# Pooling 16x16 patches of an image with matmuls alone, instead of GpSimd, VectorE and matmuls

### Which function is being tuned?

```python
# x: (64, 12, 224, 224) float32; K = 16, n = 14
pooled = x.reshape(Bb, Cc, n, K, n, K).sum(axis=(3, 5))
out = jnp.einsum('bcij,ce->bije', pooled, channel_weights)   # (64, 196, 192)
...
h = _L0_tok_ref(x, L0_tok_channel_weights)
h = h + _L0_attn_ref(_layernorm(h, axis=-1), ...)
h = h + _L0_ffn_ref(_layernorm(h, axis=-1), ...)
```

### Which lines change?

The image keeps its size in SBUF, but partition p now holds channel p mod 6 of the half and pixel row p div 6 (before: channel p div 16, row p mod 16), and there are two image buffers, each with its own semaphore; the load of an image is released by the pooling matmuls of the image two before it. The sums on GpSimd and VectorE are gone. TensorE sums rows and pixels alike: 16 matmuls for each half of the channels, one for each pixel w of the patch row, all accumulating in the same PSUM bank; each reads 196 fp32 values per partition that lie 16 values (64 bytes) apart. The loop body holds two iterations, for the two buffers.

```diff
     "vec": """
-... 5o 4k 2n 1w 0q 1z 0p 3w 2o 3z
+... 5o 4k 2n 1w 1z 0p 3w 2o 3z
     "pool": """
-2r 2v 5r 5v 4r 4v 0q0 0q1 1h 0q2 1y 3x 3y
+2r 2v 5r 5v 4r 4v 1h 1y 3x 3y
...
-        x_rows = sb("x_rows", [ROWS, 2 * TOK, PATCH])
-        x_half = sb("x_half", [ROWS, 2 * TOK, PATCH // 2])
-        x_quarter = sb("x_quarter", [ROWS, 2 * TOK, PATCH // 4])
-        row_sums = sb("row_sums", [ROWS, 2, TOK])
+        x_rows = [sb(f"x_rows{k}", [ROWS, 2, TOK, PATCH]) for k in range(2)]
...
-            def load_x(b):
+            def load_x(b, slot):
                 for c in range(CHAN):
-                    dst = x_rows[(c % CG) * PATCH:(c % CG + 1) * PATCH, (c // CG) * TOK:(c // CG + 1) * TOK, :]
-                    sp.dma_start(dst.rearrange("p (i j) w -> p i (j w)", i=GRID),
-                                 x_dram[b, c]).then_inc(x_loaded, 16)
+                    dst = x_rows[slot][c % CG:ROWS:CG, c // CG].rearrange("p (i j) w -> p i (j w)", i=GRID)
+                    sp.dma_start(dst, x_dram[b, c]).then_inc(x_loaded[slot], 16)
...
-                if name == "0q":
-                    sp.wait_ge(x_halved, 2 * b)
-                    load_x(b)
+                if name == "0q" and not (isinstance(b, int) and b + 1 >= BATCH):
+                    sp.wait_ge(pooled_raw, b)
+                    load_x(b + 1, 1 - odd)
...
-                    pe.wait_ge(rows_summed, b + 1)
+                    pe.wait_ge(x_loaded[odd], 96 * b + (96 if odd else 192))
                     t_banks[1].take(pe, i, [(pooled_split, 1, 1, 0)])
                     for c in range(2):
-                        mm = nc.tensor.matmul(bank(T1)[:, 0:TOK], pool_sel[:, c], row_sums[:, c],
-                                              start=c == 0, stop=c == 1)
+                        for w in range(PATCH):
+                            mm = nc.tensor.matmul(bank(T1)[:, 0:TOK], pool_sel[:, c], x_rows[odd][:, c, :, w],
+                                                  start=c == 0 and w == 0, stop=c == 1 and w == PATCH - 1)
                     mm.then_inc(pooled_raw, 1)
...
-            def sum_rows(b):
-
-                dve.wait_ge(x_quartered, b + 1)
-                dve.wait_ge(pooled_raw, b)
-                nc.vector.tensor_reduce(row_sums[:].rearrange("p c t -> p (c t)"), x_quarter[:], X, ALU.add
-                                        ).then_inc(rows_summed, 1)
```

More of the change, by code:

```diff
@@ L76 @@
     "vec": """
-2t1 2t3 2t5 4t1 1s 4t3 1f 4t5 3l 5n 4b0 4b1 4b2 3g 4b3 4b4 4b5 5o 4k 2n 1w 0q 1z 0p 3w 2o 3z
+2t1 2t3 2t5 4t1 1s 4t3 1f 4t5 3l 5n 4b0 4b1 4b2 3g 4b3 4b4 4b5 5o 4k 2n 1w 1z 0p 3w 2o 3z
 """.split(),
     "pool": """
-2r 2v 5r 5v 4r 4v 0q0 0q1 1h 0q2 1y 3x 3y
+2r 2v 5r 5v 4r 4v 1h 1y 3x 3y
 """.split(),
@@ L139, in build @@
         pool_sel = sb("pool_sel", [ROWS, 2, 128])
-        pool_one = sb("pool_one", [ROWS, 2, CHAN])
+        row_of = sb("row_of", [ROWS, CG])
         cw_row = sb("cw_row", [CHAN, EMBED])
@@ L240, in build @@
         zeroed = sem("zeroed")
[L242 to L245, removed]
+        x_loaded = [sem(f"x_loaded{k}") for k in range(2)]
         pooled_raw = sem("pooled_raw")
@@ L326, in iterations, with emit @@
         def iterations(eng, order, steps, banks=()):
-            def emit(i, stages, pool):
+            def emit(i, stages, pool, odd):
                 for bank_ in banks:
@@ L334, in emit @@
                         if pool:
-                            steps(name, i, i + 1)
+                            steps(name, i, i + 1, 1 - odd)
                     elif int(name[0]) in stages:
-                        steps(name, i, i - int(name[0]) + 1)
+                        steps(name, i, i - int(name[0]) + 1, odd)
             for i in range(STAGES):
[L340 to L344, removed]
+                emit(i, range(1, i + 2), True, i % 2)
+            with eng.Fori(STAGES, BATCH - 3, 2) as i:
+                emit(i, range(1, STAGES + 1), True, STAGES % 2)
+                emit(i + 1, range(1, STAGES + 1), True, 1 - STAGES % 2)
+            for i in range(BATCH - 3, BATCH + STAGES - 1):
+                emit(i, range(max(1, i - BATCH + 2), STAGES + 1), i < BATCH - 1, i % 2)
         @block.sync
         def _(sp):
-            def load_x(b):
+            def load_x(b, slot):
                 for c in range(CHAN):
-                    dst = x_rows[(c % CG) * PATCH:(c % CG + 1) * PATCH, (c // CG) * TOK:(c // CG + 1) * TOK, :]
-                    sp.dma_start(dst.rearrange("p (i j) w -> p i (j w)", i=GRID),
-                                 x_dram[b, c]).then_inc(x_loaded, 16)
+                    dst = x_rows[slot][c % CG:ROWS:CG, c // CG].rearrange("p (i j) w -> p i (j w)", i=GRID)
+                    sp.dma_start(dst, x_dram[b, c]).then_inc(x_loaded[slot], 16)
             sp.dma_start(cw_row[:], cw).then_inc(nat_loaded[0], 16)
@@ L364, in _ @@
                              ).then_inc(nat_loaded[7], 16)
-            load_x(0)
+            load_x(0, 0)
+            load_x(1, 1)
             sp.wait_ge(zeroed, 1)
@@ L371, in _, with steps @@
             sp.dma_start(b_proj[:], bproj2.unsqueeze(0).to_broadcast([HALF, EMBED])).then_inc(nat_loaded[8], 16)
-            def steps(name, i, b):
-                if name == "0q":
-                    sp.wait_ge(x_halved, 2 * b)
-                    load_x(b)
+            def steps(name, i, b, odd):
+                if name == "0q" and not (isinstance(b, int) and b + 1 >= BATCH):
+                    sp.wait_ge(pooled_raw, b)
+                    load_x(b + 1, 1 - odd)
                 if name == "5o":
@@ L387, in _ @@
             nc.gpsimd.memset(ident[:], 0.0).then_inc(setup_pool, 1)
-            nc.gpsimd.memset(pool_one[:], 1.0).then_inc(setup_pool, 1)
             nc.gpsimd.memset(lower[:], 1.0).then_inc(setup_pool, 1)
-            gp.wait_ge(setup_pool, 3)
+            gp.wait_ge(setup_pool, 2)
             nc.gpsimd.affine_select(out=ident[:], in_=ident[:], compare_op=ALU.not_equal, fill=1.0, base=0,
                                     pattern=[[-1, 128]], channel_multiplier=1).then_inc(ident_ready, 1)
-            nc.gpsimd.affine_select(out=pool_one[:], in_=pool_one[:], compare_op=ALU.is_ge, fill=0.0, base=0,
-                                    pattern=[[PATCH * CG, 2], [-PATCH, CHAN]], channel_multiplier=1
-                                    ).then_inc(setup_pool, 1)
             nc.gpsimd.affine_select(out=lower[:], in_=lower[:], compare_op=ALU.is_gt, fill=0.0, base=0,
@@ L478, in steps @@
                                                 ).then_inc(lo_ready[k], 1)
[L479 to L483, removed]
             gp.wait_ge(zeroed, 1)
@@ L615, in _ @@
             pe.wait_ge(zeroed, 1)
-            pe.wait_ge(masks_ready, 2)
+            pe.wait_ge(masks_ready, 1)
             pe.wait_ge(nat_loaded[8], 64)
@@ L785, in steps @@
                     mm.then_inc(projected[k], 1)
-            steps("0p", -1, 0)
+            steps("0p", -1, 0, 0)
             iterations(pe, "pe", steps, t_banks + s_pairs + a_banks)
@@ L810, in _ @@
             nc.vector.tensor_copy(ident16[:], ident[:]).then_inc(zeroed, 1)
-            dve.wait_ge(masks_ready, 2)
-            n = fills[0]
+            dve.wait_ge(masks_ready, 1)
+            n = fills[0] + 1
+            nc.vector.tensor_reduce(row_of[:], ident[0:ROWS, 0:ROWS].rearrange("p (k c) -> p c k", c=CG), X, ALU.add
+                                    ).then_inc(setup_vec, 1)
+            dve.wait_ge(setup_vec, n)
             for r, _ in POOL_SLOTS:
-                nc.vector.tensor_copy(pool_sel[:, :, r:r + CHAN], pool_one[:])
+                for c in range(2):
+                    nc.vector.tensor_copy(pool_sel[:, c, r + CG * c:r + CG * c + CG], row_of[:])
                 nc.vector.tensor_copy(cw_slots[:, r:r + CHAN], ident[0:CHAN, 0:CHAN])
@@ L988, in norm_factors, with steps @@
                 links.end()
-            sum_rows(0)
             split_pooled(0)
-            def steps(name, i, b):
+            def steps(name, i, b, odd):
                 k = int(name[0]) // 3
@@ L996, in steps @@
                 n = int(name[2]) if len(name) > 2 else 0
-                if name == "0q":
-                    sum_rows(b)
                 if name == "0p":
```

### What did one profiled run look like?

The page is one execution under the profiler, slowest core; times in us unless marked ns, Lnnn a source line. Parts: engine busy times, 40 slices in busy tenths (PEclk is TensorE's granted clock), DMA queues, the critical chain, the costliest instruction groups (busy, mean ns, idle before and its releaser), DMA issues.

```text
span 3336.4 us, 69712 instructions
## 1 busy us (share of the span) xinstructions
PE 2461.6 (74%) x23734; PEld 1884.7 (56%) x23734; DVE 2743.7 (82%) x5193; ACT 1546.6 (46%) x2689; POOL 1372.2 (41%) x972
## 2 busy tenths in 40 slices
PE   2587777877877877777777777777768778767786
PEld 1465555655655655555555555556556556556565
DVE  7788888888888888888888888888888888888874
ACT  0354544544544445445445445445445444454453
POOL 3543444434434344334434344344343443443321
PEclk9787887887877878878878778878778878878798
DMA  8643543543534535535435435435445345345200
GB/s 101 65 56 36 61 52 40 61 48 44 61 46 47 61 37 55 58 36 60 58 34 61 51 41 61 50 42 61 47 45 61 43 49 61 39 53 59 34 6 6
DMA packets 204400, 165.94 MB, mean 50 GB/s; under 512 B 18006, under 2 KB 204366, under 8 KB 204366
## 3 DMA queue, kind: packets, MB, share of 16 engines
q1 hardware_dynamic: 204366, 165.49, 43.9%
HBM read 155.81 MB, written 9.63 MB: 50 GB/s over the span
## 4 chain that ended last, share of the span: by engine, by line
DVE 47%; PE 42%; issue 8%; POOL 1%; DVEq 1%; DMA 0%; ACT 0%; SPq 0%; POOLq 0%; ACTq 0%
DVE x L1029 9%; PE psum L728 8%; PE psum L632 8%; PE psum L654 5%; PE psum L669 5%; DVE split L909 5%; DVE gap L968 5%; DVE gap L965 4%; PE psum L731 4%; DVE split L907 4%; PE psum L709 3%; DVE qk_rest L898 2%; DVE smax L1064 2%; DVE gap L966 2%; PE psum L699 2%
## 5 line engine op out<-in xcount | busy, mean ns | idle before, releaser
L498 ACT ACTIVATE probs<-psum 98x784 f32<-98x784 f32 x768 | 609.7, 838 | 423.9 <-PE psum L654 423.9
L477 POOL TENSOR_TENSOR split<-qk_rest,split 98x384 bf16<-98x384 f32 x256 | 235.1, 938 | 1277.4 <-DVE split L900 1277.4
L654 PE MATMUL psum<-heads 128*98 128x196 bf16 x4608 | 645.7, 279 | 42.0 <-ACT probs L498 26.2
L632 PE MATMUL psum<-ident,split 98*128 98x98 bf16 x6144 | 454.9, 239 | 232.9 <-DVE heads L915 222.8
L416 POOL TENSOR_TENSOR x_half<-x_rows 96x1568 f32<-96x1568 f32 x128 | 446.2, 3507 | 421.7 <-DMA x_rows<-in_x_dram 421.7
L654 PEld LDWEIGHTS psum<-heads 128*98 128x98 bf16 x4608 | 468.7, 141 | 231.0 <-issue 108.9
L632 PEld LDWEIGHTS psum<-ident,split 98*128 98x128 bf16 x6144 | 407.4, 117 | 295.3 <-DVE heads L915 235.7
L1064 DVE TENSOR_REDUCE smax<-psum 98x4 f32<-98x784 f32 x384 | 360.4, 966 | 129.8 <-PE psum L654 129.7
L510 ACT COPY heads<-psum 128x784 bf16<-128x784 bf16 x384 | 315.6, 822 | 325.3 <-PE psum L632 325.3
L915 DVE COPY heads<-psum 128x784 bf16<-128x784 bf16 x384 | 216.5, 564 | 276.5 <-PE psum L632 272.1
L669 PE MATMUL psum<-probs,values 128*32 128x196 f32 x6144 | 403.9, 389 | 1.1 <-ACT probs L498 1.1
(11 more groups left out here) (145 smaller groups left out, 4132.8 us busy)
## 6 DMA issues: line engine op xcount, KB each, us to landing
x_rows<-in_x_dram SPq DMA_DIRECT2D x768, 196.0 KB, 10.2
out_dram<-result SPq DMA_DIRECT2D x64, 147.0 KB
heads<-n_L_attn_qkv_weight_dram SPq DMA_DIRECT2D x1, 432.0 KB, 4.0
heads<-in_L_ffn_W_qkv_dram SPq DMA_DIRECT2D x1, 432.0 KB, 6.4
nat_b<-in_L_ffn_B_lora_dram SPq DMA_DIRECT2D x6, 48.0 KB, 4.4
nat_proj<-_L_attn_proj_weight_dram SPq DMA_DIRECT2D x1, 144.0 KB, 4.1
nat_proj<-in_L_ffn_W_proj_dram SPq DMA_DIRECT2D x1, 144.0 KB, 4.7
nat_a<-in_L_ffn_A_dram SPq DMA_DIRECT2D x1, 96.0 KB, 6.4
```

The source lines that it names most:

```text
L477: nc.gpsimd.tensor_tensor(slots[:, rows, at], rest[:, rows], slots[:, rows, 1], ALU.subtract).then_inc(lo_ready[k], 1)
L498: nc.scalar.activation(probs[k][0:HALF, g % 2, 2 * (p % 2):2 * (p % 2) + 2, :], src, ACT.Exp, scale=SCALE).then_inc(exped[k], 1)
L632: mm = nc.tensor.transpose(to[:, at:at + HALF], split[k][:, 1 - a, s, 2 * u + h, :], ident16[0:HALF, 0:HALF])
L654: mm = nc.tensor.matmul(bank(S0 + 2 * (p % 2) + h)[0:HALF, s * TOK:s * TOK + TOK], hd[:, lhs, s * HALF:s * HALF + HALF], hd[:, 1 - lhs, :] ...
```

### How fast was the old version?

| | before |
|---|---|
| time, median of 3 runs | 3320.54 us |
| span of the profiled execution | 3336.4 us |
| TensorE busy (PE) | 2461.6 us, 74% |
| VectorE busy (DVE) | 2743.7 us, 82% |
| ScalarE busy (ACT) | 1546.6 us, 46% |
| GpSimd busy (POOL) | 1372.2 us, 41% |
| mean granted TensorE clock | 0.809 |
| chain that ended last, by engine | DVE 47%, PE 42%, issue 8% |

### Did it help?

New time over old: 1.179, so slower.

The changed kernel takes 3919.08 us (median of 4 runs, 3912.39 to 3922.16) against 3322.07 us before (median of 4 runs, the three behind the 3320.54 us and one more): 1.179 times the time, with a 95% interval of 1.176 to 1.182. That is 597 us more, or about 9.5 us in each of the 63 iterations that pool an image.

What follows compares the result with a forecast made beforehand. It took TensorE's gapless stretch through the pooling and VectorE's stretch, held up by GpSimd, as bounds. Adding 10.2 us and saving about 11.5 us gave -1.3 us in some 63 iterations, about -80 us: 3240 us, range 3110 to 3640.

Steps and rivals of the forecast that it cites:

- the choice between two prices of a matmul: Pooling on TensorE: 64 records priced at the old pooling's 0.17 us each, 10.9 us, rather than at half speed.
- the rival: Pooling matmuls: reads 64 bytes apart run at half speed, another 10.9 us per iteration, about 3930 us; counted less likely.
- TensorE's added work: Pooling on TensorE's gapless stretch: 32 matmuls instead of 2 lengthen each iteration by 10.2 us.
- The saving from the removed sums: VectorE's stretch, freed from waiting on GpSimd's sums, and what follows: together about 11.5 us less per iteration.
- its terms as stated (4.6 to 5.5, 3.2, 2 and 0.7): Savings in us: norm factors 4.6 to 5.5, normalising 3.2, transposes and shorter VectorE gaps 2, wait for VectorE's reduction 0.7.
- The 2 us put at the transposes and the shorter gaps behind them: TensorE meets its input earlier and keeps full clock; with shorter VectorE gaps behind, perhaps 2 us saved per iteration.
- The net: Whole iteration: added pooling and saved waits nearly cancel, -1.3 us in each of some 63 iterations, about -80 us.
- The clock: TensorE at the transposes: it would keep its full clock, part of the perhaps 2 us saved there.

### Why was the prediction wrong: the reads 64 bytes apart?

The main cause of the loss is the distance between the values that a pooling matmul reads. With 196 values 64 bytes apart in each partition, the 64 matmul records of an image (two for each of the 32 fp32 matmuls) took 21.37 us; with the same matmuls on adjacent values they took 10.78 us, and the kernel 3226 instead of 3919 us. These 693 us are more than the whole loss of 597 us: with adjacent reads the removal of the sums outweighs the matmuls, and the kernel is 3% faster than before.

- **The step that failed** was the choice between two prices of a matmul. The prediction priced the new ones by the old pooling, which read contiguous sums: 0.17 us a record. It named the rival, half speed because of the distance, priced it at 10.9 us an iteration and 3930 us in all, and counted it less likely, "since an fp32 matmul takes its columns slowly anyway". The rival came true almost to the number: 0.33 us a record, 11.0 us an iteration (693 / 63), 3919 us. The argument against it was no measurement. What an fp32 matmul takes for its columns was already in the 0.17 us, and it hid nothing of the distance. The range ended at 3640 us and so left out the case that the text itself had priced.
- **TensorE's added work** was put at 10.2 us an iteration. With all reads adjacent, a kernel with 32 pooling matmuls took 590 us more than one with 2, 9.4 us an iteration. The place was right too: the chain runs through all of the pooling, 21.21 us of it.
- **The saving from the removed sums** was put at about 11.5 us an iteration; its terms as stated (4.6 to 5.5, 3.2, 2 and 0.7) add up to 10.5 to 11.4. With only 2 of the 32 pooling matmuls left, the kernel took 2636 us against 3327 us before, 11.0 us an iteration. The mechanism shows in VectorE's timeline: its operations on four values, which had ended only with GpSimd's sums after 1.55 and 3.38 us, took 0.15 and 0.16 us, and the normalising 1.67 instead of 4.79 us. These are 7.7 of the 11.0 us. The 2 us put at the transposes and the shorter gaps behind them had no row of their own, and no run measured them apart; the transposes themselves gained 0.35 us. The Trainium skill, in "SBUF — State Buffer", section "SBUF: two separate sides", says that a VectorE instruction with two inputs in SBUF shares a pair of SBUF ports with a GpSimd instruction that reads SBUF, and that the one that starts first holds the pair for its whole length while the other waits. The trace agrees for the operation of 3.38 us, which has both inputs in SBUF and takes 0.16 us when no sum runs beside it.
- **The net** of the two terms was put at -1.3 us an iteration, about -80 us. With adjacent reads it was -101 us (3226 against 3327 us beside it). Both terms came out somewhat smaller than forecast, 9.4 and 11.0 us, so their difference is close partly because the errors cancel. The sum was sound but for the rate of a matmul that no row of the kernel before showed.
- **The clock** was expected to stay full at the transposes, and it did: in the kernel after it was 1.00 from them up to the pooling, where 10 us of the kernel before, from the transposes on, had 0.79 on average. What it would do within the pooling, the prediction did not ask. With adjacent reads it was 1.00 through the 10.6 us of the pooling and behind it. With reads 64 bytes apart it fell to 0.50 within the pooling, and the projection behind it took 2.88 instead of 1.54 us. The pooling itself was as slow before the clock fell as after it, so the fall comes with the spaced reads and is not the cause of the loss. Its net cost is small: the pooling's own busy time accounts for 676 of the 693 us, which leaves 17 us for everything else. With adjacent reads TensorE waits 3.65 us for VectorE a little later; with spaced reads, at the half clock, it waits 0.59 us there.
- **The image loads**, now two buffers on other partitions, took no part: the pooling matmuls waited for no image.

### What carries over to other kernels?

Before a sum over the innermost dimension is moved into matmuls, look at how far apart the values lie that one matmul reads in a partition; where no row has a matmul with that spacing, price both rates and let the range hold both. An access pattern that costs nothing in instructions can double a matmul's time: here fp32 values 8 bytes apart cost hardly more than adjacent ones, and values 16 bytes apart twice as much. What is gained by freeing VectorE from GpSimd can be read off the trace beforehand, where tiny operations end together with a GpSimd operation.

### What did the runs show of the hardware?

- An fp32 matmul of 196 columns took 0.17 us a record on values 4 and 8 bytes apart, and about twice as long on values 16 (0.35 us) and 64 bytes apart (0.33 us). Distances between these were not run, nor other types. The Trainium skill, in "SBUF — State Buffer", section "Specifications (TRN2)", gives SBUF lines of 16 bytes, of which two hits each are needed for the full rate. The runs agree for TensorE's reads: with two values in 16 bytes a record took 0.17 us, with one 0.33 to 0.35 us.
- The pace of the spaced reads was the same at either clock: 7 instructions in 2.00 us at 2.4 GHz and 7 in 2.00 us at 1.2 GHz.
- TensorE's clock fell to 1.2 GHz while its row showed it as busy without a gap, in the pooling with values 64 bytes and in that with values 16 bytes apart, but not in the pooling with adjacent values. Busy in the trace was not enough here to keep the clock. Why the slow reads bring it down, no run here shows.
